# A weight quantiser that reads its blocks 64 words apart and takes maximum and lower bound in one pass

**Profile.** The page is one execution under the profiler, slowest core; times in us unless marked ns, Lnnn a source line. Parts: engine busy times, 40 slices in busy tenths (PEclk is TensorE's granted clock), DMA queues, the critical chain, the costliest instruction groups (busy, mean ns, idle before and its releaser), DMA issues.

```text
span 1403.1 us, 24783 instructions; the slowest of 8 cores (1389.6 to 1403.1 us)
## 1 busy us (share of the span) xinstructions
PE 1281.0 (91%) x8080; PEld 697.8 (50%) x8080; DVE 1080.5 (77%) x1471; ACT 684.5 (49%) x892; POOL 459.2 (33%) x425
## 2 busy tenths in 40 slices
PE   0369899999989999999899999899999999999999
PEld 0234344455545554447566566665444444444444
DVE  6877787798876998956777878768777777778775
ACT  5787575888864454433554554543223322323231
POOL 6766664565643675730222222120000000000000
PEclk9989999999999999999999999999999999999999
DMA  7689987888855589944564564297232224222312
GB/s 220 167 154 220 249 170 181 249 242 274 253 163 188 174 278 324 316 143 140 144 192 107 184 192 99 83 297 227 73 93 69 58 59 93 74 68 59 91 45 61
DMA packets 156351, 227.01 MB, mean 162 GB/s; under 512 B 103424, under 2 KB 106752, under 8 KB 152000
## 3 DMA queue, kind: packets, MB, share of 16 engines
q1 hardware_dynamic: 155488, 216.77, 51.6%
q0 software_dynamic: 736, 8.65, 5.4%
HBM read 144.38 MB, written 73.92 MB: 156 GB/s over the span
## 4 chain that ended last, share of the span: by engine, by line
PE 67%; DVE 13%; issue 6%; DMA 6%; ACT 3%; SPq 2%; POOL 2%; DVEq 1%; ACTq 0%; POOLq 0%
PE psd L768 10%; PE psg L751 9%; PE psu L751 9%; PE psg L692 7%; PE psu L692 7%; PE psd L717 7%; PE psP L833 4%; PE psP L845 3%; PE psT L664 3%; PE psP L937 3%; DMA hin<-s_h 2%; DVE wbm L1382 1%; DMA wl<-wdown 1%; PE psP L955 1%; DVE wq L1399 1%
## 5 line engine op out<-in xcount | busy, mean ns | idle before, releaser
L1837 POOL TENSOR_TENSOR wl<-wl,wiv 128x1024 f32<-128x1024 f32 (+1 forms) x68 | 174.6, 2567 | 106.1 <-DVE wiv L1387 106.0
L692 PE MATMUL psg<-Wcg,xqT 128*128 128x512 bf16 (+1 forms) x768 | 176.7, 375 | 3.5 <-ACT Wcu L1093 3.5
L692 PE MATMUL psu<-Wcu,xqT 128*128 128x512 bf16 (+1 forms) x768 | 169.6, 364 | 0.0
L751 PE MATMUL psg<-Wg,xqT 128*128 128x512 bf16 x720 | 157.3, 362 | 0.0
L751 PE MATMUL psu<-Wu,xqT 128*128 128x512 bf16 x720 | 157.3, 362 | 0.0
L717 PE MATMUL psd<-Wd,hqT 128*128 128x512 bf16 x704 | 156.7, 379 | 0.0
L768 PE MATMUL psd<-Wd,hqT 128*128 128x512 bf16 x660 | 144.9, 379 | 0.5 <-DMA hqT<-hqB 0.5
L1206 ACT ACTIVATE sg<-psg 128x512 f32<-128x512 f32 x90 | 50.1, 557 | 175.0 <-PE psg L751 175.0
L1874 POOL TENSOR_SCALAR rs<-mv 128x1 f32<-128x1 f32 x31 | 6.8, 218 | 382.6 <-DVE mv L1528 364.4
L664 PE MATMUL psT<-ident,wq 128*128 128x128 bf16 x528 | 45.5, 236 | 82.0 <-DVE wq L1399 55.6
L692 PEld LDWEIGHTS psu<-Wcu,xqT 128*128 128x128 bf16 x768 | 75.7, 99 | 80.0 <-issue 5.0
(11 more groups left out here) (156 smaller groups left out, 2414.6 us busy)
## 6 DMA issues: line engine op xcount, KB each, us to landing
hin<-s_h SPq DMA_DIRECT2D x16, 1408.0 KB, 9.9
s_h<-hc SPq DMA_DIRECT2D x80, 256.0 KB, 6.6
xin<-x SPq DMA_DIRECT2D x32, 512.0 KB, 10.8
wl<-wgate SPq DMA_DIRECT2D x22, 512.0 KB, 6.3
wl<-wup SPq DMA_DIRECT2D x22, 512.0 KB, 5.9
xl<-s_x SPq DMA_DIRECT2D x17, 512.0 KB, 5.1
wl<-wdown SPq DMA_DIRECT2D x16, 512.0 KB, 5.3
s_x<-xin SPq DMA_DIRECT2D x16, 512.0 KB, 10.0
```

Source lines behind the costliest of these rows:

```text
L692: m = t.matmul(ps[n % 3][:, 0:mw], xqT0[i][:, kk * 128:(kk + 1) * 128], Wc[w][c % 3][:, kk * mw:(kk + 1) * mw], start=(kk == 0), stop=(kk ...
L751: m = t.matmul(ps[n % 3][:, 0:mw], xT[:, kk * 128:(kk + 1) * 128], z["W" + w][:, DK * m0 + kk * mw:DK * m0 + (kk + 1) * mw], start=(kk == ...
L1837: done(g.tensor_tensor(wb(x), wb(x), over16(iv, nb), ALU.mult), name + "_scaled", *key)
```

**Old kernel.**

| What | Value |
|---|---|
| Median of 3 runs (lowest) | 1401.68 us (1401.34) |
| The profiled execution, its own time | 1404.68 us |
| Span of its slowest core | 1403.1 us |
| Spans of all cores | 1389.6 to 1403.1 us |
| PE busy | 1281.0 us (91%) |
| DVE busy | 1080.5 us (77%) |
| ACT busy | 684.5 us (49%) |
| POOL busy | 459.2 us (33%) |
| Chain that ended last | PE 67%, DVE 13%, issue 6%, DMA 6%, ACT 3%, POOL 2% |

**Reference program.**

```
def fp4_quant_dequant(x):                  # along the last dim, blocks of 16
    xb = x.reshape(shape[:-1] + (shape[-1] // 16, 16))
    scale = jnp.max(jnp.abs(xb), axis=-1, keepdims=True) / 6.0
    scale = jnp.maximum(scale, 1e-12)
    xn = xb / scale
    idx = jnp.searchsorted(_MID, jnp.abs(xn))      # 8 values: 0, .5, 1, 1.5, 2, 3, 4, 6
    return (_GRID[idx] * jnp.sign(xn) * scale).reshape(shape)

def fp4_linear(x, w):
    return jnp.einsum('bsk,nk->bsn', fp4_quant_dequant(x), fp4_quant_dequant(w))

def ffn(x, w_gate, w_up, w_down):          # w_gate, w_up [2816, 1024], w_down [1024, 2816]
    return fp4_linear(silu(fp4_linear(x, w_gate)) * fp4_linear(x, w_up), w_down)

x = x + 0.5 * ffn(layernorm(x), w_gate, w_up, w_down)      # x [8, 2048, 1024]
x = x + attention(layernorm(x), ...)                       # 16 heads of 64, linear, gated
x = x + 0.5 * ffn(layernorm(x), w_gate, w_up, w_down)
```

**Change tried.** The host puts the 16 elements of a block of gate, up and down weights 64 words apart (48 in pieces of 768): within a piece, element w of block b stands at word 64w + b. Behind the 16 rows of 64 words a seventeenth row holds the constant WMIN, the lower bound. In the `wl` buffers VectorE sets it once; `wdown` is 48 columns wider, and its 768-word pieces load it with the rest. One reduction over 17 rows then gives what two reductions gave. The scaling on GpSimd goes through the piece row by row with the reciprocals as inner dimension; the grid pass reads its source with a stride of 64 words and writes `wq` in the old order. `wsh` has four buffers instead of three. In slots 36 to 67 the pieces begin at 31 in 32 slots instead of 29 in 32.

```diff
@@ pieces_by
     if s < 68:
-        return 26 + (s - 35) * 29 // 32
-    return min(55 + (s - 67) * 13 // 16, NP)
+        return 26 + (s - 35) * 31 // 32
+    return min(57 + (s - 67) * 11 // 16, NP)
@@ build_program
-           "d": nc.dram_tensor("wdown", [DM, FFI], F32, kind="ExternalInput").ap()}
+           "d": nc.dram_tensor("wdown", [DM, FFI + 48], F32, kind="ExternalInput").ap()}
-    wl = [A(f"wl{i}", DM, F32) for i in range(5)]
+    wl = [A(f"wl{i}", DM + 64, F32) for i in range(5)]
-    wbm = A("wbm", 128, F32)
-    wsh = [A(f"wsh{i}", 64, F32) for i in range(3)]
+    wsh = [A(f"wsh{i}", 64, F32) for i in range(4)]
@@ load_w
             n, r, c, w = WPIECES[i]
+            if w < DM:
+                w = w // 16 * 17
@@ weight_inverse
-        pairs = wbm[:, 0:2 * nb].rearrange("p (b t) -> p b t", t=2)
-        done(v.tensor_reduce(pairs[:, :, 0], wb(src), AX.X, ALU.max,
-                             apply_absolute_value=True), "block_max", "w", i)
-        v.wait_ge(*at("block_max", "w", i))
-        done(v.tensor_reduce(sh[:, 0:nb], pairs, AX.X, ALU.max), "block_sh", "w", i)
+        done(v.tensor_reduce(sh[:, 0:nb], src[:, 0:17 * nb].rearrange("p (w b) -> p b w", b=nb),
+                             AX.X, ALU.max, apply_absolute_value=True), "block_sh", "w", i)
@@ block_grid
-        low = src[:, 0:nb * 16].bitcast(BF16).rearrange("p (b w t) -> p b w t", w=16, t=2)
+        low = src[:, 0:nb * 16].bitcast(BF16).rearrange(f"p {order} -> p b w t", w=16, t=2)
@@ vector_program
-        v.memset(wbm[:].rearrange("p (b t) -> p b t", t=2)[:, :, 1], WMIN)
+        for i in range(5):
+            v.memset(wl[i][:, DM:DM + 64], WMIN)
@@ grid_w
-            block_grid(v, "w", wl[i % 5], wsh[i % 3], w // 16, wq[i % 3][:, 0:w], i,
-                       step=WGRID)
+            block_grid(v, "w", wl[i % 5], wsh[i % 4], w // 16, wq[i % 3][:, 0:w], i,
+                       step=WGRID, order="(w b t)")
@@ up_vector
-                weight_inverse(v, wl[i % 5][:, 0:w], w // 16, wsh[i % 3], wiv[i % 2], i)
+                if i >= 4:
+                    v.wait_ge(*at("w_quantised", i - 4))
+                weight_inverse(v, wl[i % 5], w // 16, wsh[i % 4], wiv[i % 2], i)
@@ up_pool
-                scale_blocks(g, wl[i % 5][:, 0:w], wiv[i % 2], w // 16, "w", i)
+                x = wl[i % 5][:, 0:w].rearrange("p (w b) -> p w b", w=16)
+                iv = wiv[i % 2][:, 0:w // 16].unsqueeze(1).broadcast_to([128, 16, w // 16])
+                g.wait_ge(*at("w_inv", i))
+                done(g.tensor_tensor(x, x, iv, ALU.mult), "w_scaled", i)
@@ kernel
+    def by_place(a, width):
+        a = np.asarray(a, np.float32)
+        parts = [a[:, c:c + width] for c in range(0, a.shape[1], width)]
+        return f32(np.concatenate([p.reshape(len(a), -1, 16).transpose(0, 2, 1)
+                                   .reshape(len(a), -1) for p in parts], axis=1))
```

More of the change, by code:

```diff
@@ L1394, in block_scale, with block_grid @@
                                     ALU.mult, ALU.mult), tag + "_scaled", *key)
-    def block_grid(v, tag, src, sh, nb, dst, *key, step=P_64):
-        low = src[:, 0:nb * 16].bitcast(BF16).rearrange("p (b w t) -> p b w t", w=16, t=2)
+    def block_grid(v, tag, src, sh, nb, dst, *key, step=P_64, order="(b w t)"):
+        low = src[:, 0:nb * 16].bitcast(BF16).rearrange(f"p {order} -> p b w t", w=16, t=2)
         done(v.scalar_tensor_tensor(wb(dst), low[:, :, :, 0], step, over16(sh, nb),
@@ L1988 @@
         "wo": f32(L0_attn_Wo), "wg1": by_k(L0_attn_Wg1), "wg2": f32(L0_attn_Wg2),
-        "d_gb": f32(gb), "wgate": f32(L0_ffn_w_gate), "wup": f32(L0_ffn_w_up),
-        "wdown": f32(L0_ffn_w_down), "d_cosr": cosr, "d_sinr": sinr,
+        "d_gb": f32(gb), "wgate": by_place(L0_ffn_w_gate, DM), "wup": by_place(L0_ffn_w_up, DM),
+        "wdown": np.concatenate([by_place(L0_ffn_w_down, DM),
+                                 np.full((DM, 48), WMIN, np.float32)], axis=1), "d_cosr": cosr, "d_sinr": sinr,
         "d_ident": ident, "d_mask4": mask4,
```

**Estimate beforehand.** In the up stage TensorE was taken as bound by its products from 200 to 350 us, with waits for quantised pieces before and late. Some 4 us saved in start-up and 4 late gave -8 us: 1401.7 to 1394 us, range 1380 to 1406.

**Outcome.** Run time went up by 3.8%.

The changed kernel takes 1455.62 us against 1401.51 us for the kernel before on the same chip: a ratio of 1.038, 95% interval 1.035 to 1.041. It is slower, where 8 us less was forecast. Some executions of any kernel here run longer, with the cores of one die at a lower clock; the ratios, and the times given with the experiments (medians), leave these out.

What follows compares the result with a forecast made beforehand.

Steps and rivals of the forecast that it cites:

- the price of the wider reduction: VectorE's maximum per piece in the up stage: widening from 1024 to 1088 elements, by 1/16, adds 76 ns to 1212 ns.
- that of the grid pass: VectorE's grid pass per piece in the up stage: listed at 1253 ns, with no added time forecast for the change.
- the stretch from 200 to 350 us: Up stage, 200 to 350 us: TensorE is busy in every slice, its products alone are the chain, so nothing is gained.
- The other side: Both long VectorE passes: 256-byte distance could halve read rate, adding 2.4 us per piece; near 1500 us, one chance in six.
- The second reduction: VectorE, each of 68 pieces: dropping this 286 ns operation and its handover leaves 0.3 us saved per piece after widening.
- about 3 us, 4 forecast: Start-up: 19 pieces go before the eighth slot, saving 5.7 us at most, taken as 4 us.
- about 4.5 us, 4 forecast: Late slots: eleven pieces instead of thirteen remain, so six waits of 9.6 us shrink by some 4 us.
- Moving two pieces between slots: Slots 36 to 67: moved pieces move transposes without removing them; 2 x 0.61 us added there, given back later.

**Why the prediction was wrong.**

**The main cause.** The change lays the 16 elements of a block 256 bytes apart, and VectorE reads such a row at about two thirds of its rate. The maximum of 1088 words takes 1.29 us over neighbouring words and 1.97 us at that distance, the grid pass 1.23 and 1.87 us, each measured with GpSimd idle; in the kernel they are 2.04 and 1.82 us. VectorE gained 95.6 us of work (54.4 in the maximum, 41.2 in the grid pass) and lost 19.2 us. With the slots, the 17 rows and the single reduction kept, but both VectorE passes over neighbouring words and GpSimd's scaling in its old form, the kernel took 1393.1 us, against 1455.6 us with the full change. That is the whole loss and the gain behind it.

**The step that failed** is the price of the wider reduction, "1/16 more elements: +76 ns", and that of the grid pass, taken as unchanged. It scaled a duration by the number of elements and left out the access pattern, for which no row of the trace gave a price. Per piece the maximum cost 0.83 us more, not 0.08, and the grid pass 0.66 us more, not 0. With it fell the step that put the stretch from 200 to 350 us at nothing because TensorE was always busy there: that was right for a gain, but TensorE was busy there for 129.9 us after the change, against 149.8 before.

**The other side was named, with its mechanism right and its size too large.** The prediction gave one chance in six to strided reads at half rate, 2.4 us per piece, and a time near 1500 us. Measured were 0.83 + 0.66 = 1.5 us per piece. Nor does 1500 us follow from its own terms: 165 us more than the 358 us of work in a stage of 450 us is 523 us, 73 us over the stage, or about 1475 us. It also should have had more weight: both long passes changed their distance from 4 to 256 bytes, which the diff shows, and no operation of the trace spoke for a free stride of 16 bytes or more. The Trainium skill, page "SBUF — State Buffer", section "Door 1: The DMA port swizzle (why `[64,N]` ≈ `[32,N]`)", says that the memory has lines of 16 bytes and that two or more hits in a line are needed for full bandwidth. The measured step between 8 bytes (1286 ns) and 16 bytes (2052 ns) agrees with it: at 8 bytes two words lie in each line of 16, at 16 bytes one. The same passage goes on to give 4 fp32 words as the distance that is free. For VectorE's maximum the measurement decides otherwise: 4 words, 16 bytes, cost the full 2052 ns.

**How extra VectorE work became time.** Before, in a slot with a piece, TensorE was the bound with 3.90 us and no wait for the piece, but VectorE filled 3.85 us of that. After, maximum, reciprocal, grid pass and the product of gate and up stand end to end on VectorE in 4.96 us, and TensorE waits 0.90 us per slot. Its waits for quantised pieces after 200 us rose from 9.6 to 37.0 us.

A mean over the stage hides this: before, VectorE was idle for 92 of the first 450 us, more than the 77.9 us that it gained, and the kernel still lost 54 us.

In the start-up, before 200 us, where 19 pieces must pass before the products can run freely, the waits rose from 46.0 to 59.3 us. GpSimd's part of a piece's path was not what did it: with 0.41 us less of it per piece they stayed at 58.6 us. The two rises, 27.4 and 13.3 us, are 40.7 of the 49.8 us by which the down product starts later.

A part of the rest is TensorE's clock. The profile gives it as a mean of its two levels, 1.2 and 2.4 GHz (2.4 is 1.00): from 100 to 150 and from 150 to 200 us it was 0.85 and 0.93, against 0.97 and 0.97 before, after TensorE had been busy for 19 of the 50 us up to 100 us, against 28 before. All eight cores show it: 0.85 to 0.88 from 100 to 150 us, against 0.96 to 0.99. An estimate from the profiled core's rows, with TensorE busy for 36 and 44 us: 0.12 x 36 + 0.04 x 44 = 6 us.

**The two passes are not additive.** With the maximum alone over neighbouring words the kernel took 1417.8 us, with the grid pass alone 1416.5 us (on another chip), with both 1393.1 us. So either stride costs 23 to 25 us on top of none, and the second 37 to 39 us more. The slots say why: TensorE needs 3.90 us for one with a piece. VectorE needs 3.51 us there with no stride, 4.21 us with the grid pass strided, 4.30 us with the maximum strided and 4.96 us with both. The first stride has 0.39 us of room to use up before it lengthens the slot, most of it made by the dropped reduction; the second has none. So the slot grows by 0.31 to 0.40 us with the first and by 0.66 to 0.75 us with the second.

**What was right.** The second reduction did fall away, and without the strides the kernel gained about what was forecast, where and as it was forecast: the ratio was 0.993 (0.988 to 0.997), some 10 us (4 to 17), against 8 us. On three cores with an undisturbed clock TensorE's waits for the piece fell from 44.4 to 47.9 us to 41.2 to 44.9 us before 200 us (about 3 us, 4 forecast) and from 8.3 to 10.0 us to 4.3 to 5.5 us after (about 4.5 us, 4 forecast). That kernel quantises other blocks than the reference's, and it keeps the new slots and the fourth `wsh` buffer, so what the single reduction alone is worth was not measured. Moving two pieces between slots does nothing in the changed kernel: with the old slots it took 1455.1 us, against 1455.6. And GpSimd, whose scaling rose from 2.72 to 3.76 us, was not the cause: with its old form put back (each reciprocal held for 16 neighbouring words) it took 3.34 us and the kernel 1455.2 us.

**What to carry to other kernels.**

A layout that saves a small operation must be priced by the distance between neighbouring elements in every long pass that reads it, not by element counts; where the trace has no operation at that distance, one operation measured by itself settles it. Here up to 8 bytes was free for 32-bit words and 16 bytes cost 60%, so a saving of 0.29 us per piece was paid with 1.5 us. And look at what binds a single slot, not at the mean of the stage: VectorE filled 3.85 of TensorE's 3.90 us in each slot with a piece, so once the work that the change had saved there was used up again, every addition lengthened the slot.

**What the runs showed of the hardware that was not expected.**

- **The cost of distance is a step.** The 1088-word maximum took 1286 ns at 4 and 8 bytes, 2052 at 16, 2080 at 32, 1972 at 64 and at 256 bytes. Going from 16 to 256 bytes costs nothing more.
- **The grid pass stalls GpSimd, the maximum doesn't.** GpSimd's scaling alone takes 1.93 us in the old form and 2.34 us in the new. Beside a grid pass of 1.16 us these became 2.72 and 3.14 us, 0.8 us more for both; beside one of 1.82 us they became 3.34 and 3.76 us, 1.4 us more for both. Beside the maximum, at either distance, neither changed by more than 0.02 us. The Trainium skill, page "SBUF — State Buffer", section "Who interferes with whom", says that a VectorE instruction with two SBUF inputs contends with a GpSimd instruction that reads SBUF, and that one with at most one such input does not (outside two-port modes). The grid pass has two inputs, the maximum has one, and the traces agree. In these traces the one that starts second is delayed. In the kernel before, GpSimd's scaling mostly starts 0.23 us after the grid pass. Once it started 0.34 us ahead of one, took its 1.93 us as if alone, and the grid pass took 2.67 instead of 1.16 us:

```profile
316.85 1.93 POOL L1837 TENSOR_TENSOR wl<-wl,wiv 128x1024 f32<-128x1024 f32 x1 [1.57 <-DVE wiv L1387]
317.19 2.67 DVE L1399 SCALAR_TENSOR_TENSOR wq<-wl,wsh 128x1024 bf16<-128x1024 bf16 x1 [0.48 <-ACT wl L1069]
```

- **GpSimd's order of operands matters too.** With the reciprocals as inner dimension, read 16 times over, its scaling took 2338 ns against 1928 ns with each reciprocal held for 16 words. Why was not tried.
